# A fused two-layer block: the first block's maxima products issued twice, ones rows fetched from DRAM, seven score banks for the last block

## What was changed

Three things are done. Each `maxima` operation of block 0 over 512 keys is followed by the same eight matmuls once more, written into `sc_ps[0]` and `sc_ps[1]`, which nothing reads. From step 4 of the last block on, `scores` and the exponentials go round seven banks, the four of `mx_ps` and the three of `sc_ps`. The rows of ones are written once to DRAM and fetched from there by DMA into 3 rows of each key buffer, in place of two memsets of 32 rows by GpSimd; in the SyncE queue the first loads of context keys now stand ahead of the first store of token parts.

```diff
+            sp.wait_ge(ones_made, 1)
+            sp.dma_start(ones_d.rearrange("o (p c) -> (o p) c", p=P), ones_b[:, :]).then_inc(ones_out, 16)
...
+            def load_ones(g):
+                sp.dma_start(KB[g][SR:SR + MR, :, :], ones_d[0:1, 0:G * KEYS].to_broadcast([MR, G * KEYS])).then_inc(ones_in, 16)
+
-            parts_out(0)
             sp.wait_ge(ck_out, 16 * 3)
-            sp.wait_ge(ones_ready, 1)
+            sp.wait_ge(ph["b", "xs_ready"], 1)
+            sp.wait_ge(ones_out, 16)
+            load_ones(0)
             for c in range(T // CH, NCH):
                 load_k(0, c)
+            parts_out(0)
...
                 if i == 0:
-                    sp.wait_ge(ones_ready, 2)
+                    load_ones(1)
...
+            pool.memset(ones_b[:, :], 1.0).then_inc(ones_made, 1)
...
-            pool.memset(KB[0][SR:SR + 32, :, :], 1.0).then_inc(ones_ready, 1)
...
-            pool.memset(KB[1][SR:SR + 32, :, :], 1.0).then_inc(ones_ready, 1)
...
+        S_OPS = BLOCKS * KT * G
+        S_WIDER = ((BLOCKS - 1) * KT + 4) * G
+        S_BANKS = [mx_ps[0][:, 0, :], mx_ps[0][:, 1, :], mx_ps[1][:, 0, :], mx_ps[1][:, 1, :], *(b[:, :] for b in sc_ps)]
+
+        def score_slot(n):
+            return (n - S_WIDER) % len(S_BANKS) if n >= S_WIDER else 4 + n % SB
+
+        score_bank, score_after, held = {}, {}, {}
+        for n in range(S_OPS):
+            slot = score_slot(n)
+            score_bank[n] = S_BANKS[slot]
+            score_after[n] = held.get(slot)
+            held[slot] = n
...
-                        act.activation(PX[(KT * i + kt) % PR][0:r, h, :], sc_ps[n % SB][0:r, :], ACT.Exp,
+                        act.activation(PX[(KT * i + kt) % PR][0:r, h, :], score_bank[n][0:r, :], ACT.Exp,
...
+            def repeat_maxima(n):
+
+                c, t, j = SPANS[n]
+                if t is None:
+                    return
+                for s in range(2):
+                    h = 2 * j + s
+                    for m in range(4):
+                        at = t * P + m * QR
+                        pe.matmul(sc_ps[s][m * QR:m * QR + QR, :], QS[0][0:SR, h, at:at + QR], KB[0][0:SR, h, c * CH:c * CH + CH],
+                                  start=True, stop=True)
...
-                if n >= SB:
-                    pe.wait_ge(exp_done, n - SB + 1)
+                if score_after[n] is not None:
+                    pe.wait_ge(exp_done, score_after[n] + 1)
+                elif n >= S_WIDER:
+                    pe.wait_ge(raw_ready, BLOCKS - 1)
+                    pe.wait_ge(mrow_ready, BLOCKS)
...
-                    ins = pe.matmul(sc_ps[n % SB][m * QR:m * QR + w, :], KB[g % 2][0:SR + MR, h, at:at + w], QS[qb][0:SR + MR, h, :],
+                    ins = pe.matmul(score_bank[n][m * QR:m * QR + w, :], KB[g % 2][0:SR + MR, h, at:at + w], QS[qb][0:SR + MR, h, :],
...
             for i in range(-2, BLOCKS):
+                if i >= 0 and i % NQ == 0:
+                    pe.wait_ge(ones_in, 16 * min(i // NQ + 1, 2))
...
                             maxima(ahead, n)
+                            if ahead == 0:
+                                repeat_maxima(n)
```

More of the change, by code:

```diff
@@ L40 @@
 MR = 3
+ONES = -(-G * KEYS // P)
 QR = P // 4
@@ L71, in build @@
     depool = nc.dram_tensor("depool", (CT * P, C), F32)
+    ones_d = nc.dram_tensor("ones_d", (1, P * ONES), BF16)
     ctx = ExitStack()
@@ L94, in build @@
         ident_b = sb("ident_b", [P, P], BF16)
+        ones_b = sb("ones_b", [P, ONES], BF16)
         gates = sb("gates", [P, 4])
@@ L132, in build @@
         q_in = [sem(f"q_in{i}") for i in range(NQ)]
-        ones_ready, vones_ready, vg_ready, qk_mm, exp_done, pv_mm, mx_mm, mx_red = (sem(n) for n in (
-            "ones_ready", "vones_ready", "vg_ready", "qk_mm", "exp_done", "pv_mm", "mx_mm", "mx_red"))
+        ones_made, ones_out, ones_in, vones_ready, vg_ready, qk_mm, exp_done, pv_mm, mx_mm, mx_red = (sem(n) for n in (
+            "ones_made", "ones_out", "ones_in", "vones_ready", "vg_ready", "qk_mm", "exp_done", "pv_mm", "mx_mm", "mx_red"))
         mst_ready, mrow_mm, mrow_ready, m_in, oT_ready, oT_tr, raw_ready, norm_done = (sem(n) for n in (
@@ L442, in _ @@
                                         in_offset=bass.IndirectOffsetOnAxis(ap=plug_i[:, t:t + 1], axis=0)).then_inc(gathered, 16)
-            pool.wait_ge(ck_out, 16 * 3)
-            pool.wait_ge(ph["b", "xs_ready"], 1)
-            pool.memset(KB[0][SR:SR + 32, :, :], 1.0).then_inc(ones_ready, 1)
-            pool.wait_ge(ones_ready, 1)
             pool.wait_ge(c_p2, NT)
@@ L462, in _ @@
                 copy_v(0, c)
-            pool.wait_ge(vg_ready, NCH)
-            pool.memset(KB[1][SR:SR + 32, :, :], 1.0).then_inc(ones_ready, 1)
-            pool.wait_ge(ones_ready, 2)
             for g in range(NG - 1):
```

## What the kernel has to compute

```python
def _L1_xattn_ref(x, context, w_qkv, w_proj, b_proj):    # 16 heads of 16 dims
    qkv = (x @ w_qkv.T).reshape(B, N, 3, H, D).transpose(2, 0, 3, 1, 4)
    q, k, v = (qkv[0], qkv[1], qkv[2])
    kv = context.reshape(B, N_c, 2, H, D).transpose(2, 0, 3, 1, 4)
    k = jnp.concatenate([kv[0], k], axis=2)
    v = jnp.concatenate([kv[1], v], axis=2)
    attn = jnp.einsum('bhnd,bhmd->bhnm', q * scale, k).astype(jnp.float32)
    attn = jax.nn.softmax(attn, axis=-1).astype(dtype)
    out = jnp.einsum('bhnm,bhmd->bhnd', attn, v)
    return out.transpose(0, 2, 1, 3).reshape(B, N, C) @ w_proj.T + b_proj
```

## Baseline

| | before |
|---|---|
| time, median of 3 runs | 1910.6 us (1909.18 to 1910.74) |
| profiled execution, its own time | 1909.32 us |
| its span | 1907.5 us |
| PE busy | 1769.7 us (93%) |
| DVE busy | 1325.5 us (69%) |
| ACT busy | 1275.9 us (67%) |
| POOL busy | 54.7 us (3%) |
| mean granted TensorE clock | 0.94 |

### Its profile

One profiled execution on the slowest core, in us unless ns is written; L12 is line 12 of the kernel. 1 busy time (PEld: TensorE's weight loads), 2 busy tenths in 40 slices (PEclk: granted clock), 3 DMA queues, 4 the chain that ended last, 5 costly groups with the idle time before them and its releaser, 6 DMA issues.

```text
span 1907.5 us, 48284 instructions
## 1 busy us (share of the span) xinstructions
PE 1769.7 (93%) x21489; PEld 878.0 (46%) x21489; DVE 1325.5 (69%) x1658; ACT 1275.9 (67%) x2280; POOL 54.7 (3%) x62
## 2 busy tenths in 40 slices
PE   3479878999999999999999999999999888999999
PEld 3356811555554555544545554455554233334333
DVE  5865679889888888898888988888889015022020
ACT  2311400888888888888888888888888974443543
POOL 0320030000000000000000000000000000000000
PEclk9755955999999999999999999999999998999999
DMA  6200520300000300000040000040000000010000
GB/s 196 104 0 1 156 54 1 69 11 2 11 10 2 70 2 10 11 2 11 3 69 11 2 11 10 2 116 29 11 2 2 2 23 23 1 33 12 0 12 11
DMA packets 46604, 52.89 MB, mean 28 GB/s; under 512 B 6842, under 2 KB 40892, under 8 KB 46396
## 3 DMA queue, kind: packets, MB, share of 16 engines
q1 hardware_dynamic: 43852, 46.56, 9.2%
q0 software_dynamic: 768, 2.10, 0.3%
q10 hardware_dynamic: 1776, 1.14, 0.2%
HBM read 36.94 MB, written 12.65 MB: 26 GB/s over the span
## 4 chain that ended last, share of the span: by engine, by line
PE 80%; DVE 14%; ACT 3%; issue 2%; DMA 1%; SPq 0%; ACTq 0%; DVEq 0%
PE mx_ps L1103 19%; PE sc_ps L1125 18%; PE pv_ps L1139 18%; PE mx_ps L975 13%; DVE mp L878 9%; PE sc_ps L975 5%; PE pv_ps L975 3%; ACT PX L597 2%; DVE xs L760 1%; DMA CK<-in_ctx 1%; DVE X L742 1%; DVE bn L730 1%; DVE tmp L734 1%; PE mx_ps L1148 1%; PE mx_ps L1099 0%
## 5 line engine op out<-in xcount | busy, mean ns | idle before, releaser
L597 ACT ACTIVATE PX<-sc_ps 128x512 f32<-128x512 f32 (+1 forms) x1856 | 1042.4, 596 | 173.4 <-PE sc_ps L1125 151.8
L878 DVE TENSOR_REDUCE mp<-mx_ps 128x2 f32<-128x1024 f32 x896 | 1057.2, 1221 | 143.4 <-PE mx_ps L1103 139.8
L1125 PE MATMUL sc_ps<-QS,KB 99*32 99x512 bf16 x7360 | 692.1, 380 | 11.4 <-ACT PX L597 11.3
L1103 PE MATMUL mx_ps<-KB,QS 96*32 96x512 bf16 x7168 | 604.9, 398 | 29.8 <-issue 12.3
L1139 PE MATMUL pv_ps<-PX,Vg 128*32 128x512 f32 (+1 forms) x3712 | 499.6, 592 | 0.2 <-ACT PX L597 0.2
L1125 PEld LDWEIGHTS sc_ps<-QS,KB 99*32 99x32 bf16 x7360 | 250.7, 96 | 278.9 <-issue 116.0
L1103 PEld LDWEIGHTS mx_ps<-KB,QS 96*32 96x32 bf16 x7168 | 219.3, 97 | 328.8 <-issue 190.6
L620 ACT ACTIVATE GE<-mx_ps 128x1024 f32<-128x1024 f32 x128 | 124.0, 1021 | 92.4 <-PE mx_ps L975 92.4
L1139 PEld LDWEIGHTS pv_ps<-PX,Vg 128*32 128x32 f32 (+1 forms) x3712 | 139.6, 109 | 65.1 <-ACT PX L597 1.1
L975 PE MATMUL mx_ps<-UT,w1b 64*128 64x512 f32 x512 | 127.4, 616 | 1.9 <-ACT GE L620 1.9
L961 DVE TENSOR_TENSOR Z<-pv_ps,CB 128x512 f32<-128x512 f32 x8 | 5.5, 692 | 123.0 <-PE pv_ps L975 123.0
(11 more groups left out here) (158 smaller groups left out, 905.5 us busy)
## 6 DMA issues: line engine op xcount, KB each, us to landing
QS<-q_parts SPq DMA_DIRECT2D x96, 64.0 KB, 2.3
KB<-k_parts SPq DMA_DIRECT2D x28, 192.0 KB, 4.4
KB<-k_parts SPq DMA_DIRECT2D x28, 128.0 KB, 4.0
k_parts<-PB SPq DMA_DIRECT2D x12, 256.0 KB, 2.9
q_parts<-PB SPq DMA_DIRECT2D x12, 256.0 KB, 3.1
k_parts<-CP SPq DMA_DIRECT2D x3, 832.0 KB, 5.9
X<-in_x SPq DMA_DIRECT2D x1, 2048.0 KB, 14.9
w1b<-in_w1b SPq DMA_DIRECT2D x8, 256.0 KB, 6.7
```

Of the source, the lines that this page charges most:

```text
L597: act.activation(PX[(KT * i + kt) % PR][0:r, h, :], sc_ps[n % SB][0:r, :], ACT.Exp, scale=D ** -0.5).then_inc(exp_done, 1)
L878: v.reduce_max(mp[:, t * G + 2 * j:t * G + 2 * j + 2, c], bank[:, :, :], AX).then_inc(mx_red, 1)
L1103: ins = pe.matmul(bank[out_rows, s, :], QS[qb][0:SR, h, at:at + QR], KB[g % 2][0:SR, h, c * CH:c * CH + CH], start=True, stop=True)
L1125: ins = pe.matmul(sc_ps[n % SB][m * QR:m * QR + w, :], KB[g % 2][0:SR + MR, h, at:at + w], QS[qb][0:SR + MR, h, :], start=True, stop=True)
```

## Forecast, written ahead of the run

VectorE was taken as the limit in the first block's maxima, ScalarE in the last block. Gains of 2 us (maxima) and 6.5 us (last block) gave 1902 us, range 1897 to 1908.

## Measured

The edit saved 2.6% of the run time.

The changed kernel takes 1860.8 us (median of 4 executions, 1858.8 to 1887.1) against 1910.6 us before: the ratio is 0.9738, with a 95% interval of 0.9718 to 0.9757. It is 49.8 us faster, where 8.6 us had been forecast. The profiled execution took 1858.8 us, with a span of 1857.0 us.

The account below looks back on a forecast made before the run.

Parts of the forecast that it names:

- the ones rows are off the path: Ones rows and load order: no gain, since the first maxima product waits for last stored parts and a `Vg` memset.
- The clock in the first block's maxima: First block's maxima: repeated matmuls bring 2.4 GHz within about 4 us, costing some 1.5 us, giving back 3.6; worth about 2.
- The mis-sized term: First block's maxima: some 52 operations at 1.16 in place of 1.23 us give back 3.6 us.
- The other side: First block's maxima: clock stays at 1.2 GHz, 56 operations take 1.71 us, 27 us more, 1931 us; slower by over 0.2%: 0.10.
- Seven banks: Last block: exponentials join up, a step goes from 2.24 to 1.96 us; 25 steps save 7 us at best, or 4.3.
- The strongest doubt: First block's maxima: 1.2 GHz persists under the repeated matmuls, giving 1931 us; slower by over 0.2%: 0.10.
- Dense work brings the clock back: First block's maxima: TensorE never idle, so full clock within about 4 us, as at 332 to 336 us in the trace.

Follow-up runs that it names:

- the later memset: Against the kernel with the memset put back at the LoRA stage's start: memset waits until VectorE has normalised the 16th token tile; 1877.9 us, ratio 0.9875.

## Review

### Why the prediction was wrong, and where it was right

**Direction right, size wrong.** The forecast was 1902 us, 1897 to 1908; measured were 1860.8 us. The gain was 49.8 us in place of 8.6.

**The step that failed: "the ones rows are off the path".** The argument was that the first maxima product waits for the last stored parts and a memset of `Vg`, and both stay. Both did stay. But they came 37.2 us earlier, since GpSimd's memset of the ones rows in the first key buffer, removed by the change, ran 146 us ahead of that of `Vg` (97.4 and 243.4 us), when the LoRA stage starts. The term put at nothing was worth 37 us. That memset is the main cause of the outcome: with it alone put back, the changed kernel took 1898.2 us in place of 1860.8; with the ones rows taken from DRAM (and the loads reordered) as the only part of the change, 1874.0 in place of 1910.8. The kernel with the memset back kept the new order of the loads, which therefore is not the cause. I had asked who waits for the ones rows, and not what their writer did to its neighbours meanwhile.

**How it cost 37 us.** Its own 12.4 us were on no one's chain of waits by semaphore. But VectorE's three `tensor_scalar` beside it took 13.08 us, and 1.06 us without it; TensorE waited 8.6 us for the third. The clock was at 1.2 GHz by then in both kernels (granted clock 1.00 up to 96 us, 0.50 from about 97 us, at the end of a wait of 4.7 us for the stage's first tile). After the change TensorE went on working, and the clock rose at 103.9 us; before, it had worked for only 4.1 us when the stall stopped it, and the LoRA stage ran at 0.50 to its end. With memset and stall both kept and TensorE's pause filled with 34 products that nothing reads, the time fell from 1898.2 to 1868.3 us: 29.9 us go with the clock, 7.5 us are the rest of the stall. By the traces the stall at the low clock costs 9 us (147.9 us from the stage's first matmul to the first maxima product before, 138.9 without the memset in two executions that stayed at 0.50) and the clock 28 us more (110.9 us in the changed kernel).

That VectorE stood still agrees with the Trainium skill, "SBUF — State Buffer", section "Who interferes with whom": VectorE and GpSimd share a pair of ports as an exclusive lock, a `tensor_scalar` in a two-port mode takes it, and the later of the two waits for the whole of the other instruction. The trace names no port and no mode; it shows the 12 us. By the same section a `tensor_reduce` never contends, and this trace agrees too: beside the second memset (247.66 to 259.92 us before), 13 reductions took 16.03 us, 1.23 apart, no more than later without it. So that second memset, also removed, cost nothing by this route.

**The clock in the first block's maxima: right in mechanism, too small.** Expected were a return to 2.4 GHz after about 4 us, 1.5 us lost until then, and operations of 1.16 in place of 1.23 us, for a net 2 us. The clock came after 5 us, the operations took 1.13 us, and the stretch from the first product to the turn fell from 79.5 to 74.5 us: 5.0 us. The mis-sized term is the period, put at 0.07 us less and measured at 0.09 to 0.10 us less: over 54 operations that is 5.0 us in place of 3.6. Before the clock rose 0.9 us were lost (reductions 1.61 and 1.71 us apart) in place of 1.5, and the two shorter operations over the last 65 context keys gave 0.9 us back, which the prediction did not count (the next reduction starts 0.89 us after theirs in place of 1.32). The other side, 1.2 GHz throughout and 1931 us, did not occur.

**Seven banks: right.** Expected were steps of 1.96 in place of 2.24 us and 4.3 to 7 us. A step took 1.96 us, and with everything else of the change kept, three banks were 6.6 us slower than seven.

**The strongest doubt looked at the wrong stage.** "Dense work brings the clock back" was taken from one stretch at 332 us. The kernel's own LoRA stage spoke against it as a rule: 62 us (112 to 174) in which TensorE was busy 61.3 us by the records, at 0.50. That was visible in the trace before, with the memset next to it.

### What to carry to other kernels

A GpSimd instruction that no one waits for can still be on the path: look in the timeline for VectorE instructions that take ten times their usual time beside it, and look at the clock of the stage that follows. Filling a pause of TensorE with products that nothing reads can be worth more than removing it: here it gave 29.9 us, while removing the pause gave 9 us in the executions in which the clock stayed low, and 37 in those in which it came back. Before taking a removed instruction for free, read what its neighbours do while it runs.

### What the runs showed of the hardware that was not expected

- **A stage that can run at either clock.** The LoRA stage, with the same instructions, ran to its end at 1.2 GHz in some executions and almost throughout at 2.4 GHz in others (seen in the profiles; of the other executions told from their time and mean clock). At 0.50 it shows TensorE busy 16.00 of 16 us and takes 4.5 us a tile (products with `w_lb` at 126.38, 130.92 and 135.46 us before); at 1.00 it takes 2.5 (104.94 to 107.45 us for the turned tiles after). The low clock cost from 26 us (1887.1 against 1860.8 us) to 29 us (1902.5 against 1873.7 with the ones rows alone). With the stall and nothing in the pause all executions took the long time: four of four with the memset put back, and all 22 of the kernel before (1909.2 to 1912.3 us). With the pause filled none of four did. Without the memset it went either way, long in 6 of 17 over four kernels. The profiles hint at why it is so close, though no run tests it: in the changed kernel TensorE's first stretch of work in the stage lasted from 97.19 to 104.12 us and the clock rose at 103.9; without the repeats it lasted as long (98.86 to 105.72 us), the clock did not rise in it, and a wait of 0.66 us followed, as one does at every tile at this clock. What decides it in a given execution these runs do not settle. The Trainium skill, "TensorE: Matmul & The Clock Gate", section "HAM oscillation — how this bites in real kernels", tells of waits between bursts of matmuls that bring the array back to the low clock. Two waits here agree: that of 4.7 us ahead of the stage in every profile, and that of 11.9 us under the later memset.
- **A 12 us stall of an instruction that takes 0.22 us.** The `tensor_scalar` over 128x8 elements took 12.07 us beside the memset (12.26 us). Touching little data did not protect it.
